# Spectral mixing and a 3x3 convolution, sample after sample: other banks for the inverse, another place for the sums, fewer column parts

**Trace summary.** How to read it: one execution, slowest core, us unless ns; L and a number is a source line. 1 busy time by engine, 2 the same in 40 slices (tenths; PEclk the granted TensorE clock), 3 DMA queues, 4 the chain that set the end, 5 groups by cost and what they waited for, 6 DMA issues and landing times. The chain is left out here.

```text
span 1181.6 us, 29582 instructions
## 1 busy us (share of the span) xinstructions
PE 989.4 (84%) x12310; PEld 703.0 (59%) x12310; DVE 840.4 (71%) x1939; ACT 529.4 (45%) x933; POOL 543.5 (46%) x508
## 2 busy tenths in 40 slices
PE   3588979799897979989798998879889797988956
PEld 0236738476574846657384765738567474856746
DVE  5668595776858678696867878586775968778541
ACT  2245363543636354463635446363543726344341
POOL 3555271734627163372716346271642817254271
PEclk9669999999999999999999999999999999999878
DMA  9929299596997969799896979979597996979093
GB/s 326 338 86 272 83 260 286 147 282 189 298 255 207 290 186 273 216 291 264 224 272 186 280 227 295 243 210 286 160 288 212 269 283 179 285 205 286 2 288 75
DMA packets 396580, 274.76 MB, mean 233 GB/s; under 512 B 130912, under 2 KB 396064, under 8 KB 396192
## 3 DMA queue, kind: packets, MB, share of 16 engines
q1 hardware_dynamic: 394432, 271.92, 83.4%
q0 software_dynamic: 1056, 0.54, 0.3%
q10 hardware_dynamic: 960, 0.41, 0.1%
HBM read 137.02 MB, written 134.75 MB: 230 GB/s over the span
## 5 line engine op out<-in xcount | busy, mean ns | idle before, releaser
L358 PE MATMUL bank<-wconv,gn 128*128 128x192 f16 (+2 forms) x5904 | 425.3, 233 | 6.9 <-DVE gn L794 4.9
L358 PEld LDWEIGHTS bank<-wconv,gn 128*128 128x128 f16 x5904 | 402.8, 100 | 36.9 <-issue 28.8
L826 DVE BATCH_NORM_STATS2 stats<-img 128x6 f32<-128x512 f32 x512 | 309.5, 678 | 26.9 <-DMA img<-in_x_dram 26.9
L713 POOL TENSOR_TENSOR img<-img,half 128x512 f32<-128x512 f32 x192 | 238.9, 1272 | 194.6 <-ACT half L640 193.6
L961 DVE TENSOR_TENSOR img<-bank,img 128x512 f32<-128x512 f32 x320 | 201.3, 683 | 91.0 <-PE bank L493 90.7
L640 ACT ACTIVATE half<-bank 128x512 f32<-128x512 f32 x192 | 107.7, 596 | 186.7 <-PE bank L493 184.9
L780 DVE SCALAR_TENSOR_TENSOR img<-bank,nu,img 128x512 f32<-128x512 f32 x144 | 97.4, 694 | 124.6 <-PE bank L358 122.9
L691 POOL TENSOR_TENSOR gn<-half,gn 128x512 f16<-128x512 f32 x144 | 150.2, 1043 | 75.9 <-ACT gn L570 75.6
L493 PE MATMUL bank<-shared,et 32*128 32x512 f32 x1024 | 148.2, 660 | 42.8 <-DVE img L961 40.8
L395 PE MATMUL bank<-img,cf 128*32 128x512 f32 x1024 | 138.0, 661 | 52.1 <-DMA img<-in_x_dram 34.6
L697 POOL TENSOR_TENSOR erow<-erow,ecol 32x260 f32<-32x260 f32 x16 | 10.9, 680 | 303.1 <-ACT ecol L578 303.1
(11 more groups left out here) (114 smaller groups left out, 800.5 us busy)
## 6 DMA issues: line engine op xcount, KB each, us to landing
img<-in_x_dram SPq DMA_DIRECT2D x72, 1024.0 KB, 11.3
out_dram<-img SPq DMA_DIRECT2D x64, 1024.0 KB, 9.4
out_dram<-img SPq DMA_DIRECT2D x64, 520.0 KB, 6.5
out_dram<-img SPq DMA_DIRECT2D x64, 504.0 KB, 9.1
img<-in_x_dram SPq DMA_DIRECT2D x56, 520.0 KB, 4.9
img<-in_x_dram SPq DMA_DIRECT2D x56, 504.0 KB, 7.2
img<-in_mix_dram SPq DMA_DIRECT2D x2, 1024.0 KB, 6.7
halo<-img POOLq DMA_DIRECT2D x32, 16.5 KB, 4.5
```

Source lines behind the costliest of these rows:

```text
L358: last = nc.tensor.matmul(conv_ps(u)[:, at:at + (hi - lo) * C], gn[:, gh, j, 2 - a:2 - a + P], wconv[:, wh, a, lo * C:hi * C], start=(j == ...
L713: nc.gpsimd.tensor_tensor(part, part, half[:, copied % 3, :], ALU.add).then_inc(x1_pool, 1)
L826: last = nc.vector.bn_stats(stats[:, c, :], img[k][:, :, c, :])
```

**Starting point.**

| | before |
|---|---|
| median of 3 runs | 1195.79 us (1194.43 to 1208.25) |
| profiled execution, its own time | 1183.38 us |
| its span | 1181.6 us |
| mean granted TensorE clock | 0.946 |

**Task.**

```python
# x: (16, 32, 256, 256) f32; groups of two channels
def layer0(x):                      # spectral mixing, lowest 16 x 16 modes
    g = group_norm(x, G=16)
    x_sub = fft2(g)[:, :, :16, :16]
    out_ft[:, :, :16, :16] = einsum('bimn,iomn->bomn', x_sub, w_real + 1j * w_imag)
    return x + ifft2(out_ft).real

def layer1(x):                      # 3x3 convolution by FFTs of size 512, cut out of the middle
    g = group_norm(x, G=16)
    full = ifft2(fft2(pad(g)) * fft2(pad(weight)))
    return x + full[:, :, sh:sh + 256, sw:sw + 256] + bias
```

**Patch.** The sums over partitions stand five convolution pieces earlier, and the addition of convolution bank 1 comes after the variance. The bursts of the inverse from the fourth on take other banks (SBANK, DRAINED), the fourth burst stands among the convolution pieces, and the burst that waits for `conv_added` is the sixth instead of the fifth. VectorE adds banks 7 and 8 ahead of the fifth burst instead of the fourth. In the upper half, pieces 3 and 2 are still stored and loaded in a right and a left part; pieces 1 and 0 go as whole rows after the last convolution bank. A subtraction on GpSimd in the setup is cut in four for each of its two parts.

```diff
-        SBANK = [(2, 3, 6, 7) if b < 3 else (0, 1, 2, 3) if b % 2 else (6, 7, 4, 5) for b in range(8)]
-        DRAINED = [None, 0, 1, 2, None, 3, 4, 5]
+        SBANK = [(2, 3, 6, 7)] * 3 + [(0, 1, 2, 3), (6, 7, 0, 1), (4, 5, 2, 3), (6, 7, 0, 1), (4, 5, 2, 3)]
+        DRAINED = [None, 0, 1, 2, 3, None, 4, 5]
...
-        FIRST_LOAD, NEXT_LOAD = 32, 48
+        FIRST_LOAD, NEXT_LOAD = 32, (32, 32, 48, 48)
...
                 sp.wait_ge(x1_dve, N_DVE * n)
                 sp.wait_ge(x1_pool, N_ACT * n)
-                for q in QS:
+                for q in QS[0:2]:
                     send(q, OUTW, W, right_stored[q])
                 if load:
                     sp.wait_ge(halo_in, 32 * n)
-                    for q in QS:
+                    for q in QS[0:2]:
                         sp.wait_ge(right_stored[q], 16 * n)
                         fetch_part(q, OUTW, W)
...
                 sp.wait_ge(conv_added, 9 * n)
-                send(QS[0], 0, OUTW, left_stored[QS[0]])
+                wide_to = (W, W, OUTW, OUTW)
+                send(QS[0], 0, wide_to[QS[0]], high_stored[QS[0]])
                 for i, q in enumerate(QS):
                     if load:
-                        sp.wait_ge(left_stored[q], 16 * n)
-                        fetch_part(q, 0, OUTW)
+                        sp.wait_ge(high_stored[q], 16 * n)
+                        fetch_part(q, 0, wide_to[q])
                     for to in QS[1:3] if i == 0 else QS[3:4] if i == 1 else ():
-                        send(to, 0, OUTW, left_stored[to])
+                        send(to, 0, wide_to[to], high_stored[to])
...
                 if v < 2:
                     pe.wait_ge(x1_dve, N_DVE * n + dve_done(7))
-                    pe.wait_ge(s_copied, N_ACT * n + act_done(7))
...
                     corner_turn(prev, 0)
-                    pe.wait_ge(x1_dve, N_DVE * n)
-                    pe.wait_ge(s_copied, N_ACT * n)
+                    pe.wait_ge(s_copied, N_ACT * prev + act_done(7))
...
-                        if i >= 1:
+                        if i == 3:
+                            conv_slot(prev, 2, 0, 5)
+                        elif i >= 1:
                             conv_slot(prev, i - 1)
 
                 pe.wait_ge(moments_ready, n + 1)
                 nc.tensor.matmul(bank[2][:, 0:P], ones[:, :], moments[:, :, :, :], start=True, stop=True).then_inc(sums_mm, 1)
+                if has_prev:
+                    conv_slot(prev, 2, 5)
...
-                    elif b == 4:
+                    elif b == 5:
                         if has_prev:
                             pe.wait_ge(conv_added, 9 * n)
...
-                conv_run(7, 16)
-                for b in range(3, 8):
+                conv_run(7, 11)
+                over_h(3)
+                conv_run(11, 16)
+                for b in range(4, 8):
                     over_h(b)
...
                     .then_inc(moments_ready, 1)
-                conv_add_of(1)
...
                 nc.vector.tensor_scalar(col(sc, VE), col(sc, VAR), 0.0, EPS, ALU.max, ALU.add).then_inc(var_ready, 1)
+                conv_add_of(1)
                 rsqrt(RS, VE, var_ready, dev_ready)
...
                     elif b == 3:
                         advance(9, "variance")
                         conv_add_of(6)
+                    elif b == 4:
+                        advance(1, "over")
                         conv_add_of(7)
                         conv_add_of(8)
-                        advance(1, "over")
```

More of the change, by code:

```diff
@@ L180, in bass_spectral_then_conv @@
         right_stored = [sem(f"right_stored{q}") for q in range(4)]
-        left_stored = [sem(f"left_stored{q}") for q in range(4)]
+        high_stored = [sem(f"high_stored{q}") for q in range(4)]
         act_step = sem("act_step")
@@ L276, in turn_over @@
                 sp.wait_ge(x1_pool, N_ACT * (n - 1) + act_done(4))
+                if n == samples:
+                    sp.wait_ge(halo_in, 32 * n)
                 for q in QS:
@@ L316, in _ @@
                 sp.wait_ge(low_stored[q], 16 * samples)
-                sp.wait_ge(right_stored[q], 16 * samples)
-                sp.wait_ge(left_stored[q], 16 * samples)
+                if q >= 2:
+                    sp.wait_ge(right_stored[q], 16 * samples)
+                sp.wait_ge(high_stored[q], 16 * samples)
             sp.wait_ge(edge_stored, 16 * samples)
@@ L385, in step @@
                     corner_turn(prev, 0)
-                    pe.wait_ge(x1_dve, N_DVE * n)
-                    pe.wait_ge(s_copied, N_ACT * n)
+                    pe.wait_ge(s_copied, N_ACT * prev + act_done(7))
                 for i, q in enumerate(QS):
-                    pe.wait_ge(loaded[k][q], FIRST_LOAD + NEXT_LOAD * use)
+                    pe.wait_ge(loaded[k][q], FIRST_LOAD + NEXT_LOAD[q] * use)
                     if i > 0 or has_prev:
@@ L679, in weights_lo @@
                 for ri in range(2):
-                    last = nc.gpsimd.tensor_tensor(wmix[:, 1, ri].rearrange("p n o -> p (n o)"), wraw[:, ri],
-                                                   wmix[:, 0, ri].rearrange("p n o -> p (n o)"), ALU.subtract)
+                    for m in range(0, M, 4):
+                        last = nc.gpsimd.tensor_tensor(wmix[:, 1, ri, m:m + 4], wraw[:, ri, P * m:P * m + 4 * P]
+                                                       .rearrange("p (n o) -> p n o", o=P), wmix[:, 0, ri, m:m + 4], ALU.subtract)
                 last.then_inc(weights_done, 1)
@@ L819, in step @@
                 for i, q in enumerate(QS):
-                    dve.wait_ge(loaded[k][q], FIRST_LOAD + NEXT_LOAD * use)
+                    dve.wait_ge(loaded[k][q], FIRST_LOAD + NEXT_LOAD[q] * use)
                     for c in range(8 * q, 8 * q + 8):
```

**Effect.** The kernel now needs 0.89% more time.

| | before | changed |
|---|---|---|
| median of 20 runs | 1194.99 us (1188.19 to 1208.25) | 1205.26 us (1198.74 to 1211.10) |
| profiled execution, its own time | 1183.38 us | 1208.10 us |
| its span | 1181.6 us | 1206.2 us |
| mean granted TensorE clock in it | 0.946 | 0.929 |

Ratio 1.0089, 95% interval 1.0070 to 1.0108: slower by about 0.9%, 10 us. The profiled execution of before is 12 us under the median of its kernel, so the two spans (24.6 us apart) overstate the difference; they are good for where the time lies in a sample, not for how much it is in all. All ratios leave out the runs that took over 1.5% longer than the fastest of the same kernel, so they can differ a little from the ratio of the medians.

A forecast was written before the change was run, and what follows sets the result against it. The prediction took a loop through the transfers, not one engine, as the bound. Per sample 0.85 + 1.14 - 0.9 = 1.1 us, 16 us over 15 samples, a little taken off: 1,209 us, range 1,172 to 1,234.

The forecast's parts named there:

- the loop of store, load and transform: Left-column store waits for the last added convolution bank, its load for that store, the next image for the load.
- a shorter drain of the inverse: End of the inverse: claimed not to be the limit; shortening its drain mostly lengthens the wait for the second piece's load.
- the column change costs 0.85 us: Image queue: second piece's load queues behind the third piece's store, now whole rows, 0.85 us more a sample.
- the other added bytes fall in slack: Image queue: the fourth piece's extra bytes were claimed to fall in slack of 2 to 4 us.
- The split into whole rows and parts behind the 0.85: Image queue before: 149 MB whole rows, 445 us at 335 GB/s; 123 MB parts in the remaining 540 us.
- its estimate of 230 GB/s for parts: Image queue: estimated rate of part transfers, by which 520 KB takes about 2.25 us and 1,024 KB about 3.1.
- the fourth burst adds its 1.14 us to the loop: TensorE: the fourth burst now comes before the last convolution bank, adding 1.14 us a sample.
- the earlier sums give back 0.9 us: VectorE's normalisation starts behind an earlier transpose, taking 0.9 us off the 1.60 us wait in front of the mixing.
- The forecast of 13 us: Whole kernel: 1.1 us a sample, 16 us over 15 samples, a little taken off, giving 1,209 us.
- The column term: The 0.85 us a sample charged to the second piece's load behind the third piece's whole-row store.

**Why the prediction was right, and where a step of it was not.**

The prediction said 1,209 us, 1.1 us more a sample; the changed kernel took 1205.26 us against 1194.99, +10 us, ratio 1.0089 (1.0070 to 1.0108). The direction and the loop behind it came out. That the size came so close is partly luck, as the end of this section says.

The kernel is held by a loop. When VectorE has added the last convolution bank, the image queue makes its first store of the finished image's upper half, the next image's pieces load behind the stores, TensorE transforms the four pieces in order as they land, and the work from the fourth piece on ends with the next last bank.

**The main cause of the slower time is the column change, with the fourth burst close behind it; together they cost more than the earlier sums give back.** On a chip where before took 1177.65 us, the column change alone made the kernel 22 us slower (1.9%, 1.4 to 2.4%). There, moving the fourth burst among the convolution pieces as well cost 14.5 us more, and the earlier sums added to the column change gave back 20 us. The column change is the larger of the two costs in this count, but its lead isn't shown: on the same chip the whole change without the column change took 1.0029 of before (0.9990 to 1.0068), and the whole change without the move of the burst 1.0025 (0.9989 to 1.0062). Storing and loading two of the four pieces of the upper half as whole rows saves transfer work (the image queue was busy 870 us instead of 985), but it moves the right columns' 504 KB per piece and direction from a stretch where the queue would wait for the convolution anyway (its stores waited for VectorE's convolution additions 370.5 us instead of 272.9) to the stretch behind the last convolution bank, where the next sample's work waits for it.

**That the kernel is held by the loop of store, load and transform, and that a shorter drain of the inverse only lengthens a wait: right.** With the fourth burst among the pieces, the first piece's transform starts 8.3 us after the loop's first store instead of 9.1, and the second no sooner than before (15.9 us against 15.6).

**That the column change costs 0.85 us because the second piece's load comes later, and that the other added bytes fall in slack: the step that failed.** With the column change alone, the second piece started at 15.57 us in the loop, as before (15.61): its load was issued 0.2 us sooner and landed at the same point (15.5 us against 15.6). The third piece moved, from 20.25 to 21.41 us; its wait for its load went from 0.07 to 1.36 us in the mean. That load was issued at the same point of the loop (12.8 us against 12.7) and landed at 21.4 us instead of 19.1, while two transfers there now have 1,024 KB instead of 520 KB: the fourth piece's store ahead of it and the load itself. Slack of 1.1 us took half of that. The third piece's start moved by 1.2 us with the column change alone and by 1.6 us in the whole change, not by 0.85. The split into whole rows and parts behind the 0.85 was a little off (142.6 MB of images and 2.1 MB of weights in whole rows, not 149), which leaves its estimate of 230 GB/s for parts where it was. With the fourth piece's store moved behind the third piece's load, the third piece started 1.2 us sooner, so that store has a part in it; the part of the load's own length was not measured alone. The fourth piece's own load did stay within its slack, as foreseen (it landed at 25.3 us and the transform began at 29.1; before 22.0 and 27.3, so 5.3 us of slack where the prediction had 2 to 4); but that slack can't take a later issue too, for with the same move its load landed at 30.2 us and was waited for by 2.1 us, and the kernel took 1220.10 us against 1208.44 for the changed one on the same chip.

**That the fourth burst adds its 1.14 us to the loop: right.** The part from the fourth piece to the next last bank is 43.04 us in the changed kernel and 41.85 us with the burst alone put back (on another chip); where the sums stand at their old place it is 44.03 us with the burst moved and 42.62 without, both on one chip. That is 1.2 and 1.4 us. In time it was 14.5 us on top of the column change (1213.92 against 1199.41 us on one chip), 1.0 us for each of 15 samples.

**That the earlier sums give back 0.9 us: right in size.** The wait in front of the mixing fell from 1.55 to 0.77 us a sample, and the same part of the loop by 0.8 us with the burst at its old place (42.62 to 41.85) and by 1.0 us with it moved (44.03 to 43.04, two chips). In time it gave back 20 us with the column change in (1179.78 against 1199.41 us), more than the 13.5 us that 0.9 us make over 15 samples.

**What the prediction left out.** Two things. With the burst among the pieces, TensorE idles 2.1 us ahead of the first piece, and the transforms after it run partly at half the clock: the first piece's took 2.93 us in the mean instead of 1.92, the third's 2.40 instead of 1.92. The first piece's is hidden, since the second waits for its load in any case; of the third's 0.5 us, 0.2 us shows in the loop (7.2 us from the third piece to the fourth instead of 7.0). And outside the steady part the changed kernel is ahead: its third sample began at 150.9 us instead of 154.8, and after the sixteenth sample's start it ended 2.8 us sooner (1206.2 - 1087.3 against 1181.6 - 1059.9). In the two profiles 2.4 us a sample, 31 us, less these 7 us make the 24.6 us between the spans.

**Where luck came in.** The forecast of 13 us met 10 us, but not term by term. The column term was too small by 0.35 to 0.75 us a sample and sat at another piece, the sums gave back more time than foreseen, and the 7 us gained outside the steady part were not in the sum. In the two profiles the steady part grew by 2.4 us a sample, not 1.1; the profiled execution of before was a quick one, and by the medians it is less, an estimated 1.3 us (10 and 7 us over 13 samples). On another chip the same change made a difference of 0.7 us in all, where the same forecast would have been far off.

Open: the net size. On another chip the changed kernel was no slower than before (1208.44 us against 1207.71, ratio 1.0016, 0.9985 to 1.0047), while the parts, measured on a third chip, add up to some 1.5 to 2%. The changed kernel was not run on that chip, so whether the parts don't add up or the chips differ isn't told apart, and the column change has no price by itself on the chip of the result. The kernel before varied most between chips, 1177.65 to 1207.71 us.

**What to carry to other kernels.**

Saved transfer work is worth nothing where the queue was about to wait anyway; ask of each byte on which side of the wait it stands. Here 115 us less queue time came with a slower kernel. When a loop runs through several loads in order, check each of them against the moment its reader arrives, not only the one that is waited for now: the added bytes hit the next in line, which had almost no wait (0.07 us) and only 1.1 us of slack. And an engine's work that is pulled ahead of the loop's gate costs its full length: here 1.2 to 1.4 us of loop for a burst of 1.14 us.

**What the runs showed of the hardware.**

The spread between runs of one kernel goes with the granted clock: over 23 runs of the kernel before on one chip, times from 1167.81 to 1193.18 us went with the clock at a correlation of -0.94, 10 us for each 0.01; over 21 runs on another chip it was -0.72. Between these two chips the mean clock fell from 0.947 to 0.935 and the median rose by 30 us, more than twice what 10 us for each 0.01 makes of it (an estimate of 12 us).

TensorE fell to the lower of its two levels (1.2 instead of 2.4 GHz) around the waits at a sample's start: the same 16 matmuls took 1.92 us at the full clock and up to 3.64 us after idle times of 2 to 6 us. The kernels with the fourth burst among the pieces had mean clocks of 0.913 to 0.932, those without it 0.935 to 0.957. The Trainium skill, page "TensorE: Matmul & The Clock Gate", section "HAM oscillation — how this bites in real kernels", describes this pattern, a wait for a transfer after which the next group of matmuls starts at half rate; the trace agrees, with 3.33 us behind the 3.58 us wait shown above, though not every such wait had it (1.92 us behind 2.29 us).

The image queue moved the same 271.92 MB in 985 us with 394,432 packets and in 870 us with 332,032, about 1.8 ns of the queue's time for each packet fewer. The Trainium skill, page "DMA: Bandwidth & Descriptors", section "Why small descriptors are slow (HBM only)", puts a fixed overhead on each packet inside the engine; the trace agrees in direction, 115 us less at equal bytes; no run here isolates the overhead of one packet.
